# 64-state scan stage: the last columns stay in the result slots, which are widened, shifted by a column and filled in alternating directions

### Which function is being tuned?

```python
A = -jnp.exp(A_log)                                  # 128 channels x 64 states
delta = jax.nn.softplus(dt_raw @ W_dtr + b_dtr)
deltaA = jnp.exp(delta[..., None] * A[None, None])
dBu = delta[..., None] * B_ssm[:, :, None, :] * u[..., None]
_, h = jax.lax.associative_scan(_scan_comb, (deltaA, dBu), axis=1)   # h = deltaA * h_before + dBu, along 4096 places
y = jnp.einsum('bldn,bln->bld', h, C_ssm) + u * D_param
```

### What was edited?

The copies to `carry`, the tile and the semaphore `kept` go, and with them VectorE's wait on it. Each slot of `h` grows from 1024 to 1056 columns. A slot is used 16 times in a chunk (`USES`), and each use fills a window of 1024 columns one column away from that of the use before, so that a column at the edge of each earlier window stays untouched: that edge column is the state's last one. Odd chunks fill their windows from right to left (`along(K)`), so the last column lies at the left edge; the scan writes backwards, and the product reads the slot backwards. A scan takes its start value straight from the column that the same state's last scan left in the same slot.

```diff
--- before.py
+++ after.py
@@ -467,6 +467,7 @@
     PAIRS = S1 // 2
     BLK = CH // 128
     HS, DS, CS, XS = 4, 4, 7, 4
+    USES = S1 // HS
     ctx = ExitStack()
     with ctx:
         sb = lambda name, shape, dt=F32: ctx.enter_context(nc.sbuf_tensor("l1_" + name, shape, dt))
@@ -476,7 +477,7 @@
         half = lambda j: slice(j * BANK, (j + 1) * BANK)
         taps = sb("taps", [128, 9, C])
         rows_dram = nc.dram_tensor("l1_rows_dram", [NCH * S1, CH], F32, kind="Internal").ap()
-        h = sb("h", [128, HS, CH])
+        h = sb("h", [128, HS, CH + 2 * USES])
         hc = sb("hc", [128, CS, CH])
         decay = sb("decay", [128, DS, CH])
         xt = sb("xt", [128, XS, BANK])
@@ -494,7 +495,6 @@
         z1, z2 = sb("z1", [128, CH]), sb("z2", [128, CH])
         z3, rows_sb = usq, z1[0:S1, :]
         part = z2[0:PARTS * SEL, 0:CH // 2].bitcast(BF16)
-        carry = sb("carry", [128, S1])
         zero = sb("zero", [128, 1])
         var = sb("var", [128, BLK])
         root = sb("root", [128, BLK])
@@ -521,7 +521,7 @@
         delta_ready = sem("delta_ready"); du_ready = sem("du_ready"); duT_mm = sem("duT_mm"); duT_out = sem("duT_out")
         conv_mm = sem("conv_mm"); silu_out = sem("silu_out"); g_out = sem("g_out")
         b_mm = sem("b_mm"); inp_done = sem("inp_done"); xt_ready = sem("xt_ready"); xt_mm = sem("xt_mm")
-        decay_ready = sem("decay_ready"); scan_done = sem("scan_done"); kept = sem("kept")
+        decay_ready = sem("decay_ready"); scan_done = sem("scan_done")
         c_in = [sem(f"c_in_{i}") for i in range(CS)]
         crossed_in = sem("crossed_in"); first_half_mm = sem("first_half_mm")
         hc_done = sem("hc_done"); sum_mm = sem("sum_mm"); y_out = sem("y_out"); yg_ready = sem("yg_ready")
@@ -531,11 +531,18 @@
             if count > 0:
                 engine.wait_ge(signal, count)
 
-        def keeps_before(P):
-
-            K, k = divmod(P, PAIRS)
-            b, c = divmod(K, NC)
-            return 2 * (b * (NC - 1) * PAIRS + min(c, NC - 1) * PAIRS + (k if c < NC - 1 else 0))
+        def window(unit):
+
+            K, q = divmod(unit, S1)
+            first = q // HS if K % 2 else 2 * USES - 1 - q // HS
+            return slice(first, first + CH)
+
+        def last_column(unit):
+            own = window(unit)
+            return own.start if unit // S1 % 2 else own.stop - 1
+
+        def along(K):
+            return slice(None, None, -1) if K % 2 else slice(None)
 
         def turned_before(P):
             return P // PAIRS * len(TURNED) + sum(k < P % PAIRS for k in TURNED)
@@ -990,10 +997,8 @@
             def product(unit):
                 K, q = divmod(unit, S1)
                 pool.wait_ge(scan_done, unit + 1)
-                if K % NC < NC - 1:
-                    nc.gpsimd.tensor_copy(carry[:, q:q + 1], h[:, unit % HS, CH - 1:CH]).then_inc(kept, 1)
                 pool.wait_ge(c_in[unit % CS], 16 * (unit // CS) + 16)
-                nc.gpsimd.tensor_tensor(hc[:, unit % CS, :], h[:, unit % HS, :], hc[:, unit % CS, :],
+                nc.gpsimd.tensor_tensor(hc[:, unit % CS, :], h[:, unit % HS, window(unit)][:, along(K)], hc[:, unit % CS, :],
                                         ALU.mult).then_inc(hc_done, 1)
 
             squares(0, 0)
@@ -1087,13 +1092,12 @@
                     dve.wait_ge(xt_mm, halves_before(P, odd) + 2)
                 else:
                     dve.wait_ge(inp_done, P + 1 - turned_before(P))
-                if not odd:
-                    at_least(dve, kept, keeps_before(P - 1) if P else 0)
                 dve.wait_ge(decay_ready, unit + 1)
                 at_least(dve, hc_done, unit - HS + 1)
-                before = carry[:, q:q + 1] if K % NC else zero[:]
-                nc.vector.tensor_tensor_scan(h[:, unit % HS, :], decay[:, unit % DS, :], odd_in if odd else even_in,
-                                             before, ALU.mult, ALU.add).then_inc(scan_done, 1)
+                at = last_column(unit - S1) if K % NC else 0
+                before = h[:, unit % HS, at:at + 1] if K % NC else zero[:]
+                nc.vector.tensor_tensor_scan(h[:, unit % HS, window(unit)][:, along(K)], decay[:, unit % DS, :],
+                                             odd_in if odd else even_in, before, ALU.mult, ALU.add).then_inc(scan_done, 1)
 
             dve.wait_ge(weights_in, 32)
             nc.vector.memset(zero[:], 0.0)
```

### What does the profiler show before the change?

The page is one execution under the profiler, slowest core; times in us unless marked ns, Lnnn a source line. Parts: engine busy times, 40 slices in busy tenths (PEclk is TensorE's granted clock), DMA queues, the critical chain, the costliest instruction groups (busy, mean ns, idle before and its releaser), DMA issues. The chain is left out here.

```text
span 10336.1 us, 147095 instructions
## 1 busy us (share of the span) xinstructions
PE 9223.6 (89%) x50532; PEld 4656.2 (45%) x50532; DVE 8280.1 (80%) x7254; ACT 8167.7 (79%) x15277; POOL 6021.7 (58%) x3396
## 2 busy tenths in 40 slices
PE   9999999999888888888888899989999998888885
PEld 6767767777533333333333344433333333333332
DVE  7858858668499999999999811129999999999997
ACT  5646646556499999999999755559999999999995
POOL 0000000000099899899899600019999999999996
PEclk9999999999899999999999999999999999999997
DMA  0000000000055555555555400015656565656666
GB/s 39 0 1 0 0 1 0 0 0 0 16 175 182 185 180 180 184 182 180 185 179 181 132 8 8 8 51 187 199 195 201 193 198 193 199 194 199 195 200 226
DMA packets 338555, 1249.82 MB, mean 121 GB/s; under 512 B 39280, under 2 KB 39408, under 8 KB 334448
## 3 DMA queue, kind: packets, MB, share of 16 engines
q1 hardware_dynamic: 338032, 1243.13, 36.6%
HBM read 1144.40 MB, written 56.62 MB: 116 GB/s over the span
## 5 line engine op out<-in xcount | busy, mean ns | idle before, releaser
L1901 POOL TENSOR_TENSOR l_ring<-l_ring 128x1024 f32<-128x1024 f32 x1024 | 2453.6, 2426 | 154.6 <-DVE l_ring L1979 153.5
L996 POOL TENSOR_TENSOR l_hc<-l_h,l_hc 128x1024 f32<-128x1024 f32 x1024 | 2419.0, 2369 | 94.1 <-DVE l_h L1095 89.2
L1979 DVE TENSOR_TENSOR_SCAN l_ring<-l_ring,l_carry,l_ps 128x1024 f32<-128x1024 f32 x960 | 2199.3, 2332 | 1.0
L1095 DVE TENSOR_TENSOR_SCAN l_h<-l_decay,l_carry,l_ps 128x1024 f32<-128x1024 f32 x768 | 1754.6, 2331 | 18.6 <-ACT l_decay L866 7.0
L116 POOL COPY l_qm<-l_q 128x128 f32 x128 | 82.1, 643 | 2576.4 <-PE l_ps L188 2180.9
L882 ACT ACTIVATE l_xt<-l_duT,l_BT 128x128 f32<-128x128 f32 x4736 | 1441.2, 388 | 13.3 <-PE l_ps L698 13.2
L1791 ACT ACTIVATE l_xt<-l_duT,l_BT 128x128 f32<-128x128 f32 x4096 | 1247.1, 390 | 0.0
L1583 PE MATMUL l_ps<-l_ring,w_sb 64*64 64x512 f32 x8192 | 1187.1, 652 | 0.8 <-PE l_ps L1583 0.4
L715 PE MATMUL l_ps<-l_hc,w_sb 64*64 64x512 f32 x8192 | 1155.6, 635 | 2.3 <-POOL l_hc L996 1.8
L212 PE MATMUL l_ps<-l_attnT,l_vT 128*128 128x128 f32 x8192 | 1096.2, 277 | 1.3 <-ACT l_attnT L283 1.3
L212 PEld LDWEIGHTS l_ps<-l_attnT,l_vT 128*128 128x128 f32 x8192 | 1014.6, 192 | 138.0 <-issue 114.7
(11 more groups left out here) (239 smaller groups left out, 15004.1 us busy)
## 6 DMA issues: line engine op xcount, KB each, us to landing
l_hc<-l_rows_dram SPq DMA_DIRECT2D x1024, 512.0 KB, 4.7
l_ring<-l_rows_dram SPq DMA_DIRECT2D x1024, 512.0 KB, 5.1
l_crossed<-l_delta SPq DMA_DIRECT2D x160, 256.0 KB, 3.8
l_gate_dram<-l_gate SPq DMA_DIRECT2D x32, 512.0 KB, 6.6
l_recon_dram<-l_recon SPq DMA_DIRECT2D x32, 512.0 KB, 6.6
l_gate<-l_gate_dram SPq DMA_DIRECT2D x32, 512.0 KB, 5.5
l_xw<-x_dram SPq DMA_DIRECT2D x30, 513.5 KB, 6.7
x_dram<-x SPq DMA_DIRECT2D x16, 512.0 KB, 2.6
```

The costliest lines, as they stand in the source:

```text
L996: nc.gpsimd.tensor_tensor(hc[:, unit % CS, :], h[:, unit % HS, :], hc[:, unit % CS, :], ALU.mult).then_inc(hc_done, 1)
L1095: nc.vector.tensor_tensor_scan(h[:, unit % HS, :], decay[:, unit % DS, :], odd_in if odd else even_in, before, ALU.mult, ALU.add).then_inc ...
L1901: nc.gpsimd.tensor_tensor(hc[:, unit % CS, :], h[:, unit % HS, :], hc[:, unit % CS, :], ALU.mult).then_inc(hc_done, 1)
L1979: nc.vector.tensor_tensor_scan(h[:, unit % HS, order], decay[:, unit % DS, order], x_now[:, order], before, ALU.mult, ALU.add).then_inc(sc ...
```

### What were the times without the change?

| | |
|---|---|
| time, median of 3 runs | 10,350.09 us (10,337.53 to 10,355.27) |
| span of the profiled execution | 10,336.1 us |
| 64-state stage (the window of the rows below) | 2,840 to 5,890 us of the span |
| whole span: PE, VectorE (DVE), ScalarE (ACT), GpSimd (POOL) busy | 89%, 80%, 79%, 58% |

### Did it help?

About level: a run takes 0.26% less time than it did.

The changed kernel takes 10,320.6 us (median of 9 runs, 10,312.7 to 10,325.3) against 10,350.1 us: a ratio of 0.9974 with a 95% interval of 0.9966 to 0.9983. It is faster by 0.26%, about 27 us (29.5 by the two medians).

The account below looks back on a forecast made before the run. The prediction took VectorE to bound the 64-state stage. Nine blocked Newton operations at 2.18 us give 19.6 us, less a little, so 18 us off 10,350 makes 10,332 us, range 10,312 to 10,365.

Parts of the forecast that it names:

- What bounds the stage: 64-state stage: VectorE bounds it, busy 2,948 of 3,050 us; roughly 143 us of GpSimd copies removed mostly become idle time.
- Scan and reversed writing: VectorE's 1,024 scans in the 64-state stage keep number and length, 2.33 us each, also when writing backwards.
- The freed Newton step: Two tiny VectorE operations a chunk: without copies, most of 9 blocked instances of the second escape GpSimd's product, saving 18 us.
- The term for the first operation: Newton step on VectorE: a little off the 19.6 us saving for instances still blocked or waiting longer at the first operation.
- A column's shift should cost nothing: 64-state stage: moving the window of a slot by a column was put at no cost.
- The rival: GpSimd's backward products in 8 of 16 chunks cost a quarter more, 2.96 us, ending near 10,470 us; slower had 0.14.

### Why the prediction came out as it did

The changed kernel takes 10,320.6 us, 0.26% less than before. The prediction said 10,332 with a range of 10,312 to 10,365, so the time lies inside; the gain of 27 us is one and a half times the 18 us forecast. The likeliest outcome by its chances, a change within 0.2%, did not come. One step of it missed, and another was right in the total partly by luck.

**Main cause.** The stage is bound by VectorE, and VectorE got back time that it had spent waiting for GpSimd's products in the Newton step, four 128x8 operations once a chunk. The first two of them, which read both operands from SBUF, ended only when a running product did, which takes 2.37 us in the kernel before; they took 13.7 + 22.2 us before and 16.0 + 2.5 after, 17.4 of the 25.3 us that the stage lost. Nearly all of the rest, 7.8 us, are shorter waits ahead of VectorE's other operations. With one operand of these operations moved to PSUM, and copies and slots as before, the kernel took 10,308.5 us beside 10,341.8. With that edit on both kernels, the change was worth only 7 us. What freed the Newton step is that GpSimd runs less far behind VectorE: in the ninth chunk the last product ahead of it ended 4.77 us after its scan before, and 3.55 with the copies alone taken away. The shorter lag came from two parts of the change: removing only the copies and the wait for them gave 10,321.4 us (stage 15.2 us shorter), the shifted slots with the copies back gave 10,326.0 (stage 11.6 us shorter).

**What bounds the stage: right.** The prediction said that VectorE does and that the removed GpSimd time, some 143 us, mostly turns into idle time. GpSimd was busy 272 us less in the stage's window and the stage became 25 us shorter. Its size was off: taking away the copies alone freed 94 us of GpSimd, as their records overlap those of the products, and the rest of the 272 came from faster products.

**Scan and reversed writing: right.** The scan kept its length, 2,333 ns beside 2,331, backwards and shifted.

**The freed Newton step: right mechanism, total right, split wrong.** The prediction said that the second operation is held by a product in chunks with copies, and that GpSimd lags about 1 us less without them, which frees it; the lag fell by 1.2 us. It forecast that 9 blocked instances of the second operation would save 19.6 us, less a little for a longer wait of the first. Nine were blocked, 2.34 to 2.36 us each, though not in every chunk with copies: in three of those twelve it took 0.17. The group fell by 19.7, in the changed kernel and with the copies alone taken away. The term for the first operation was mis-sized. With the copies gone and the products still at 2.37 us, it grew from 13.7 to 25.6 us, so the pair gave 7.8 us, not 18: an operation that escapes the next product still sits out the current one. In the changed kernel it grew only to 16.0, so the pair gave 17.4. That this lies near the forecast is luck: the products had become faster, which was not foreseen. VectorE's other waits, which the prediction left out, gave 7.8 us more in the changed kernel (80.7 us beside 88.5) and 5.6 with the copies alone gone. Why each of them shortens was not tested. The largest, VectorE's wait for TensorE's broadcast, 20.8 to 12.5 us, also moved between kernels of the same products and copies (17.8 us with both operands of the product shifted alike).

**"A column's shift should cost nothing": wrong for GpSimd.** For the scan it holds. GpSimd's products it changes: half of them took 2.00 us instead of 2.36. The prediction put this at nothing without a row on GpSimd. Products of the changed kernel on GpSimd, in an even chunk and then in the first units of an odd one (start us, duration us, x2 is two in a row):

```profile
2858.97 2.00 POOL L1001 TENSOR_TENSOR l_hc<-l_h,l_hc 128x1024 f32<-128x1024 f32 x1 [1.51 <-DVE l_h L1099]
2861.21 2.00 POOL L1001 TENSOR_TENSOR l_hc<-l_h,l_hc 128x1024 f32<-128x1024 f32 x1 [0.24 <-DVE l_h L1099]
2864.72 4.66 POOL L1001 TENSOR_TENSOR l_hc<-l_h,l_hc 128x1024 f32<-128x1024 f32 x2 [1.51 <-DVE l_h L1099]
...
3032.59 4.68 POOL L1001 TENSOR_TENSOR l_hc<-l_h,l_hc 128x1024 f32<-128x1024 f32 x2 [1.07 <-DVE l_h L1099]
3040.05 2.00 POOL L1001 TENSOR_TENSOR l_hc<-l_h,l_hc 128x1024 f32<-128x1024 f32 x1 [2.78 <-DVE l_h L1099]
```

The time steps between 2.00 and 2.35 within a chunk, at the ninth unit of the even one (2,864.72) and at the fifth of the odd one (3,040.05), that is when the window moves on by a column. With all slots of `h` two columns off and nothing else changed, all products took 2.00 us and the kernel 10,301.5, 40 us less than before. With `hc` shifted alike they were back at 2.37 us and 10,340.5.

**The rival: wrong.** The prediction feared that GpSimd might read a slot backwards more slowly, which would have ended the kernel near 10,470 us. In the odd chunks the backward products took 2.00 or 2.36 us like the forward ones: direction is free, phase is not. The sum for it was also a little low: the trace has eight other GpSimd operations a chunk, not seven, 18.0 us together instead of 16.6.

### What carries over to other kernels?

An engine that is off the critical path can still hold the bounding engine for the length of one of its instructions: look among the tiny operations of the bounding engine for durations far over their minimum, and see whether they end together with an operation of the other engine. Moving one operand of two such operations to PSUM took 33 us off this kernel with a two-line edit, at least as much as the restructuring did (27 us; the intervals overlap). Where GpSimd combines two f32 tiles from SBUF, try one of them two columns off: it took 2.37 us down to 2.00 for each product and 40 us off this kernel, where the bounding engine waited for these products.

### What did the runs show of the hardware?

- **Phase of GpSimd's operands.** A 128x1024 f32 product of two SBUF tiles, written over the second, took 2.00 or 2.36 us (in the changed kernel 1.98 to 2.05 or 2.33 to 2.41). In the changed kernel's even chunks the window starts at column 31, 30, 29, 28 and so on for units 0 to 3, 4 to 7, 8 to 11, 12 to 15; the products took 2.00, 2.00, 2.36, 2.36 and repeated so. In the odd chunks reading starts at column 1,023, 1,024, 1,025, 1,026 and goes down; they took 2.36, 2.00, 2.00, 2.36. Counted in groups of four columns (16 bytes) from the slot's start, with `hc` read upwards from the start of a group, both say the same: fast when `h` crosses into a new group one or two columns after `hc` does, slow when it crosses together with it or three columns after. The start at column 2 (fast, 1,999 ns) and the common shift of both (slow, 2,367 ns) fit. That the groups are those of the memory is inferred; the runs show only the period of four.
- **A block of one product by a 128x8 operation.** VectorE's 0.17 us operations with two SBUF operands took up to 2.43 us under GpSimd's product (the longest in the changed kernel with the copies put back), and with one operand in PSUM 0.161 to 0.165. In all kernels, each of these operations that took over 0.2 us ended 0.02 to 0.03 us after a product. The last Newton operation also reads two SBUF operands where `root` lies in SBUF, but was never caught, 0.17 us in the mean. A `tensor_scalar` from SBUF to SBUF took up to 1.58 us there, 0.17 at least.
